# Attention stage: SyncE places the second half's shift rows ahead of the next group's loads, and GpSimd sets the rows of ones

### Which function is being tuned?

```python
qkv = jnp.einsum('bsd,od->bso', x, w_project)      # x is normalised
q, k, v = ...                                      # split and moved to b, head, s, 32
att = jnp.einsum('bhqd,bhkd->bhqk', q, k) / math.sqrt(HEAD_DIM)
att = jnp.where(causal[None, None, :, :], jnp.float32(-1000000000.0), att)
att = jax.nn.softmax(att, axis=-1)
out = jnp.einsum('bhqk,bhkd->bhqd', att, v)
```

### Which lines change?

SyncE calls `place_rows(c, b, 1)` at the head of a group's list and not after the loads for the next group (or, in the last group, after the loads of later weights). The memset of the two rows of ones in kT moves from VectorE to GpSimd, with a semaphore of its own, and TensorE waits for both semaphores.

```diff
@@ SyncE, quad(c, b, before, after)
                 g = c * B + b
+                place_rows(c, b, 1)
                 if after:
                     s.hold(sp, s_full, Z + g * JOBS)
                     load(*after)
                     s.hold(sp, pv_ok, Z + g * len(STEPS) * 2)
                     load_v(*after)
                 else:
                     for w, name in late_weights:
                         sp.dma_start(...)
-                place_rows(c, b, 1)
                 if before:
                     store(*before)
@@ GpSimd
+            nc.gpsimd.memset(kT[K_ROWS:K_ALL, :, :, :], 1.0).then_inc(rows_of_ones_ok, 1)
+            pool.wait_ge(rows_of_ones_ok, Z + 1)
             nc.gpsimd.memset(zeros[:, :, :], 0.0).then_inc(z_ok, 1)
@@ TensorE, before the first group
-            pe.wait_ge(small_ok, Z + 4)
+            pe.wait_ge(small_ok, Z + 1)
+            pe.wait_ge(rows_of_ones_ok, Z + 1)
@@ VectorE
             nc.vector.memset(ones[:, :], 1.0).then_inc(small_ok, 1)
-            nc.vector.memset(kT[K_ROWS:K_ALL, :, :, :], 1.0).then_inc(small_ok, 3)
```

More of the change, by code:

```diff
@@ L1286, in attend @@
         ps_l = s.ps("ps_l", [P, NO, CH])
-        consts, small_ok, cast_ok, z_ok, w_in = (s.sem(n) for n in ("consts", "small_ok", "cast_ok", "z_ok", "w_in"))
+        consts, small_ok, rows_of_ones_ok, cast_ok, z_ok, w_in = (s.sem(n) for n in (
+            "consts", "small_ok", "rows_of_ones_ok", "cast_ok", "z_ok", "w_in"))
         s_full, exp_ok, a_full, top_ok, topm_ok, first_ok, shift_ok, r_full, rows_ok = (s.sem(n) for n in (
```

### What does the profiler show before the change?

How to read it: one execution, slowest core, us unless ns; L and a number is a source line. 1 busy time by engine, 2 the same in 40 slices (tenths; PEclk the granted TensorE clock), 3 DMA queues, 4 the chain that set the end, 5 groups by cost and what they waited for, 6 DMA issues and landing times. The chain is left out here.

```text
span 3170.1 us, 33390 instructions
## 1 busy us (share of the span) xinstructions
PE 2358.0 (74%) x9729; PEld 1353.9 (43%) x9729; DVE 1866.3 (59%) x2342; ACT 990.8 (31%) x1419; POOL 964.2 (30%) x549
## 2 busy tenths in 40 slices
PE   7999566666666676582699496889889589249992
PEld 3444222222222222272555374333343477249992
DVE  4777599999999999866000444544554531324443
ACT  3545233323323323221210210333344121036661
POOL 1111276666666666402100200000000021234345
PEclk9999889989989999896799797977899789679996
DMA  3443567666567576256300455332241621368876
GB/s 137 157 153 144 191 226 217 192 209 224 162 215 215 165 231 216 92 210 227 111 27 10 178 200 179 103 113 95 93 133 61 244 83 41 117 225 278 282 269 246
DMA packets 245269, 528.80 MB, mean 167 GB/s; under 512 B 22724, under 2 KB 77140, under 8 KB 244532
## 3 DMA queue, kind: packets, MB, share of 16 engines
q1 hardware_dynamic: 233028, 486.23, 46.0%
q0 software_dynamic: 12144, 41.43, 3.5%
HBM read 367.75 MB, written 159.57 MB: 166 GB/s over the span
## 5 line engine op out<-in xcount | busy, mean ns | idle before, releaser
L596 POOL TENSOR_TENSOR scan_inp<-scan_du,scan_b_bc 128x1024 f32<-128x1024 f32 x256 | 601.3, 2353 | 373.8 <-DVE scan_h L611 308.0
L611 DVE TENSOR_TENSOR_SCAN scan_h<-scan_decay,scan_inp 128x1024 f32<-128x1024 f32 x256 | 582.1, 2278 | 36.3 <-POOL scan_inp L596 35.9
L673 PE MATMUL scan_ps_y<-scan_hc,scan_ident 128*128 128x512 f32 x1024 | 514.0, 626 | 75.8 <-DVE scan_y L623 75.8
L582 ACT ACTIVATE scan_decay<-scan_delta,scan_a_cur 128x1024 f32<-128x1024 f32 x256 | 286.1, 1118 | 639.9 <-DVE scan_h L611 639.9
L655 PE MATMUL scan_ps_c<-scan_cs,scan_sel 96*128 96x512 bf16 x512 | 161.2, 398 | 269.1 <-DVE scan_hc L635 236.5
L635 DVE TENSOR_TENSOR scan_hc<-scan_h,scan_ps_c 128x1024 f32<-128x1024 f32 x256 | 306.1, 1196 | 46.8 <-PE scan_ps_c L655 46.8
L673 PEld LDWEIGHTS scan_ps_y<-scan_hc,scan_ident 128*128 128x128 f32 x1024 | 203.4, 200 | 256.8 <-issue 137.4
L1514 ACT ACTIVATE att_p<-att_ps_s 128x512 f32<-128x512 f32 (+3 forms) x384 | 177.6, 489 | 299.6 <-PE att_ps_s L1438 155.6
L655 PEld LDWEIGHTS scan_ps_c<-scan_cs,scan_sel 96*128 96x128 bf16 x512 | 34.4, 100 | 477.9 <-DVE scan_hc L635 421.5
L1415 PE MATMUL att_ps_a<-att_kT,att_q 96*128 96x512 f32 (+3 forms) x384 | 169.9, 466 | 53.0 <-DVE att_top L1540 17.1
L1540 DVE CUSTOM_DVE_ANT_0 att_junk<-att_ps_a,att_mask 128x128 f32<-128x128 f32 (+3 forms) x256 | 123.4, 488 | 145.1 <-PE att_ps_a L1415 142.8
(11 more groups left out here) (298 smaller groups left out, 4501.9 us busy)
## 6 DMA issues: line engine op xcount, KB each, us to landing
scan_b_bc<-s_b SPq DMA_DIRECT2D x256, 512.0 KB, 10.4
s_xs<-att_zeros POOLq DMA_DIRECT2D x31, 512.0 KB, 4.7
moe_xs<-s_xs SPq DMA_DIRECT2D x31, 512.0 KB, 5.6
moe_wgu<-in_wg SPq DMA_DIRECT2D x31, 512.0 KB, 3.9
moe_wgu<-in_wu SPq DMA_DIRECT2D x31, 512.0 KB, 4.7
moe_wd<-in_wd SPq DMA_DIRECT2D x31, 512.0 KB, 5.3
s_ys<-moe_y SPq DMA_DIRECT2D x31, 512.0 KB, 5.9
scan_cs<-s_c SPq DMA_DIRECT2D x48, 256.0 KB, 15.5
```

The lines of the kernel that those rows point to most:

```text
L582: nc.scalar.activation(decay[:, n % RD, :], delta[:, b, :], ACT.Exp, scale=a_cur[:, b, n:n + 1]).then_inc(exp_ok, 1)
L596: nc.gpsimd.tensor_tensor(inp[:, n % R, :], du[:, b, :], b_bc[:, k, :], ALU.mult).then_inc(inp_ok, 1)
L611: nc.vector.tensor_tensor_scan(h[:, n % NH_, :], decay[:, n % RD, :], inp[:, n % R, :], 0.0, ALU.mult, ALU.add).then_inc(scan_ok, 1)
L673: last = nc.tensor.matmul(ps_y[:, half * 512:half * 512 + 512], ident[:, :], hc[:, n % R, half * 512:half * 512 + 512], start=(n == 0), st ...
```

### How fast was the old version?

| what | value |
|---|---|
| time, median of 3 | 3166.08 us (3165.99 to 3179.08) |
| the profiled execution | 3171.81 us, span 3170.1 us |
| mean granted TensorE clock | 0.884 |
| PE busy over the span | 2358.0 us (74%) |
| DVE, ACT, POOL busy over the span | 1866.3, 990.8, 964.2 us |
| L1435 (scores), PE, x384 | 164.4 us busy, 23.0 us idle before them |
| L1415 (tiles), PE, x384 | 169.9 us busy, 53.0 us idle before them |

### What was predicted before the run?

TensorE was taken to set the pace in the attention stage, with VectorE and ScalarE about half busy. Sum: -23 + 65 + 17 - 7 - 1 = +51 us, about 3217 us; range 3193 to 3240.

### What happened to the run time?

The edit cost 2.4% of the run time.

| kernel | time, median | ratio to before, 95% interval |
|---|---|---|
| before | 3170.76 us (3165.99 to 3179.08) | |
| after | 3247.82 us (3241.76 to 3252.05) | 1.0239, 1.0208 to 1.0270 |

The change makes the kernel slower by 77 us. All of it lies in the attention stage: from SyncE's first issue of the stage to the first load of the next stage it was 520.3 us (1942.60 to 2462.86) and is 600.9 us (1941.87 to 2542.73).

The account below looks back on a forecast made before the run.

Parts of the forecast that it names:

- the length of the new stop: Attention stage, TensorE at the next group's first tile: a stop of about 9.3 us, 65 us over seven groups.
- the difference in what the clock costs: Attention stage, behind TensorE's stops: 6 us lost per new stop, 42 us against some 25 now, 17 more.
- what VectorE gives back: Attention stage: VectorE's normalisation falls into the new stop and gives back perhaps 1 us a group, 7 us.
- What the change takes away: Attention stage: TensorE's wait for the second half's shift rows goes, 22.9 us over five of eight groups.
- Where the new stop comes: Attention stage: TensorE stops at the next group's first tile, right behind the rows' transposes, in seven groups.
- What the memset gives: Attention stage's start: GpSimd's memset frees VectorE for 6.88 us, of which about 1 us shows.

### Why it became slower, and why the prediction had the direction and not the size

The main cause, shown: SyncE now issues the next group's loads only when the second half's rows exist, which is when TensorE wants the first tile of that group. TensorE stands at it in seven groups, 75.9 us in all, where it had stood 22.9 us for the rows. With the loads of three of the four heads put back ahead of the rows, and nothing else, no such wait is left and the kernel takes 3135.3 us, 1.1% less than the kernel before the change (ratio 0.9891, 0.9862 to 0.9920), while the changed kernel takes 3247.8 us. With the memset back on VectorE instead, and the new order kept, it takes 3249.6 us: the order makes the loss.

The forecast was a kernel 51 us slower, about 3217 us; it became 77 us slower, 3247.8 us. The mechanism that it named is the one that the runs show, and three terms of its sum were mis-sized: the length of the new stop, the difference in what the clock costs, and what VectorE gives back. Point by point:

- What the change takes away. The forecast was that the wait for the shift rows, 22.9 us, goes. It went: TensorE waits for them nowhere.
- Where the new stop comes. The forecast put it at the first tile of the next group, in each of the seven groups that load for a next one. It is there, in all seven.
- How long the new stop is. The forecast was 9.3 us, from the time that the first loads took at the stage's start, 65 us in all; measured 75.9 us, so this step failed. This term was too small because of what else is on the DMA engines. Two of the stops are 8.1 and 8.6 us; the five others are 10.9 to 12.7 us, and in those GpSimd issues three writes of zeros (four in the longest), 512 KB each, at the time of the first loads (ahead of the first of the two there is no group to normalise, and ahead of the second all zeros have been written). The normalisation of the previous group's second half releases them, and it runs right behind the rows' transposes. The forecast saw that normalisation fall into the stop and counted it as a gain, and did not follow what it sets off. With those writes moved behind the other normalisation all seven stops are 8.3 to 8.9 us, 60.1 us in all, and the kernel takes 3227.4 us. So the writes add 15.8 us, and without them the stops are 4.9 us shorter than forecast. The Trainium skill, page "DMA: Bandwidth & Descriptors", section "Queues, rings and completion order", says that a DMA engine takes turns between the queues that have work for it; the trace agrees in so far as loads and writes come from two queues and the loads took 8.6 us to the tile beside the writes and 5.2 us without.
- What the clock costs. The forecast had about 6 us of clock loss for each new stop, 42 us, against "some 25 now", so 17 more; measured 28.6 us more. This step failed. The measure is the seven periods from the transposes for the second half's rows in one group to those in the next: without their stops on transfers they take 434.4 us, and 405.8 us before. The forecast's parts do not fit each other: 3 us a stop, which it read from the kernel before, is 15 us over five stops and not 25, and would have given 27 us more. That reading is off too: it took 41 to 43 us for the second half of a group without a stop, and the two such groups take 38.6 and 38.5 us (2001.79 to 2040.36, 2319.02 to 2357.56). How the 28.6 us divide between the 42 and the 25 depends on the level that is held to be free of stops, and stays open. Against the 391.9 us of the kernel with three heads' loads put back ahead, the loss is 42.5 us after and 13.9 us before. Against seven times the 52.5 us that a group without a stop takes at full clock in the kernel before, 367.5 us, it is 66.9 and 38.3 us. That the slower work behind a stop is the clock and not the refilling of the engines is shown: with 36 matmuls whose result is thrown away on TensorE in each stop, added to the kernel with the writes moved, the stretch outside the stops falls from 430.7 to 392.8 us and the time from 3227.4 to 3203.5 us, though the loads come no earlier. The Trainium skill, page "TensorE: Matmul & The Clock Gate", section "Part 1: The HAM clock gate", says "the default state is throttled, and activity releases the throttle"; the trace agrees that filling the stop keeps the clock up, 0.95 to 0.97 where it was 0.73 to 0.76 in two such periods. It also shows that the release can be late: behind the 12.00 us stop of the changed kernel's second group the clock stayed at 0.50 for 43 us, in which TensorE was busy 41.47 us.
- What VectorE gives back. The forecast took off 7 us because the normalisation falls into the stop. Nothing of it shows, so this step failed: TensorE's waits for VectorE's maxima were 22.5 us and are 21.9 us.
- What the memset gives. Forecast about 1 us; the stretch from the stage's first issue to the first transposes of a second half went from 51.6 to 50.5 us, and back to 51.6 with the memset on VectorE.

The sum by the traces is -22.9 + 75.9 + 28.6 - 1.1 = 80.5 us, and the stage grew by 80.6 us; the forecast's was 51. Of the 29 or so that it missed, 11 are the length of the stops (16 for the writes beside the loads, less 5), 12 the clock, and 7 the gain that did not come.

### What carries over to other kernels?

A queue that serves two consumers in order should be sorted by when each consumer wants its data, not by which wait the profile shows: a transfer moved ahead takes with it the wait for its own producer, and all that stands behind it inherits that wait. Ask too what the engine freed or delayed by the move sets off at that moment. A stop of TensorE costs its own length and then the slower clock behind it, in the changed kernel a further 6 to 10 us per stop, by the level it is held against. Price that second part from a run or stretch without stops, and take the same level for before and after.

### What did the runs show of the hardware that was not expected?

- How long the low clock lasts after a stop differs widely. In the changed kernel, after the 8.12 us stop of the first group, the granted clock was 1.00 again by 2006 us, 5 us after TensorE resumed; after the 12.00 us stop of the second it stayed at 0.50 from 2062 to about 2111 us, although TensorE was busy 21.83 of the first 23 us and 13.64 of 14 us later on. After the second group's stop of 8.81 us, with the writes moved, it stayed low from 2062 to about 2093 us. The length of the stop alone does not tell it, and no run here settles what does.
- A short wait can be followed by the low clock too. In the kernel with three heads' loads put back ahead, TensorE waited 2.12 us for VectorE up to 2060.08, and the granted clock was 0.50 from 2060 to 2066 us and 0.99 in the next 2 us.
- SyncE's own issuing slows down beside other traffic: in the second group three loads of 128 KB took 2.97 us to issue beside GpSimd's writes, and 1.30 us with the writes moved away.
